# Attention scores as 64-row matmuls, two heads at a time in the two row halves of the array

## What was changed

In the first attention the scores of heads `2c` and `2c + 1` are issued together. Each matmul reads only the 64 rows of its head's half of `kT` and `qT`; the two heads alternate, head `e` into bank `e`. The group waits for both probabilities of the pair before, and is issued after odd heads.
In the layers the scores of units `u` and `u + 1` are issued together: the two mask matmuls over 128 rows, then four score matmuls over 64 rows that alternate between the halves and banks. They are issued after the turn of odd units, where before the scores of unit `u + 2` followed the turn of every unit `u`. Other engines' code is the same.

```diff
--- before.py
+++ after.py
@@ -852,15 +852,18 @@
                         ins = pe.transpose(B4[:, 1, t * P:(t + 1) * P], qk[s][:, t, INNER:INNER + P], ident[:, :])
                     ins.then_inc(aqT_ps[s], 1)
 
-                    def scores(hd):
-
-                        if hd >= 2:
-                            pe.wait_ge(ap_sb[s], ap_sb.at(k, hd - 2))
+                    def scores_of_pair(c):
+
+                        for e in range(2):
+                            if c:
+                                pe.wait_ge(ap_sb[s], ap_sb.at(k, 2 * c - 2 + e))
                         for kb in range(TILES):
-                            ins = pe.matmul(B4[:, hd % 2, kb * TOK:(kb + 1) * TOK],
-                                            kT[s][:, hd % 2, 0, kb * P:(kb + 1) * P], qT[s][:, hd // 2, :],
-                                            start=True, stop=True)
-                        ins.then_inc(as_ps[s], 1)
+                            for e in range(2):
+                                ins = pe.matmul(B4[:, e, kb * TOK:(kb + 1) * TOK],
+                                                kT[s][rows(e), e, 0, kb * P:(kb + 1) * P], qT[s][rows(e), c, :],
+                                                start=True, stop=True)
+                                if kb == TILES - 1:
+                                    ins.then_inc(as_ps[s], 1)
 
                     def values(hd):
 
@@ -877,11 +880,11 @@
                     yield
                     pe.wait_ge(aqT_sb[s], aqT_sb.at(k, 2))
                     pe.wait_ge(av_sb[s], av_sb.at(k, 0))
-                    scores(0)
+                    scores_of_pair(0)
                     for hd in range(HEADS):
                         yield
-                        if hd + 1 < HEADS:
-                            scores(hd + 1)
+                        if hd % 2 and hd + 1 < HEADS:
+                            scores_of_pair((hd + 1) // 2)
                         yield
                         values(hd)
                     for t in range(TILES):
@@ -916,20 +919,24 @@
                         transpose4(B4[:, 2 + part, :],
                                    qk[s][:, 0, part * INNER:(part + 1) * INNER]).then_inc(qkT_ps[s], 1)
 
-                    def scores(u):
-
-                        t, heads = unit(u)
-                        if u >= 2:
-                            pe.wait_ge(p_sb[s], p_sb.at(k, l * UNITS + u - 2))
+                    def scores_of_units(u):
+
+                        t, _ = unit(u)
                         kk = keys(t)
-                        sc = B4[:, u % 2, :].rearrange("p (e n) -> p e n", e=2)
-                        pe.matmul(sc[:, :, kk], identb[:, :],
-                                  maskb[:, t, kk].unsqueeze(1).broadcast_to([P, 2, kk.stop - kk.start]),
-                                  start=True, stop=False)
-                        for e, hd in enumerate(heads):
-                            ins = pe.matmul(sc[:, e, kk], qT[s][:, hd // 2, t * P:(t + 1) * P],
-                                            kT[s][:, hd % 2, hd // 2, kk], start=False, stop=(e == 1))
-                        ins.then_inc(s_ps[s], 1)
+                        sc = [B4[:, e, :].rearrange("p (a n) -> p a n", a=2) for e in range(2)]
+                        for e in range(2):
+                            if u:
+                                pe.wait_ge(p_sb[s], p_sb.at(k, l * UNITS + u - 2 + e))
+                            pe.matmul(sc[e][:, :, kk], identb[:, :],
+                                      maskb[:, t, kk].unsqueeze(1).broadcast_to([P, 2, kk.stop - kk.start]),
+                                      start=True, stop=False)
+                        for a in range(2):
+                            for e in range(2):
+                                hd = unit(u + e)[1][a]
+                                ins = pe.matmul(sc[e][:, a, kk], qT[s][rows(e), hd // 2, t * P:(t + 1) * P],
+                                                kT[s][rows(e), e, hd // 2, kk], start=False, stop=(a == 1))
+                                if a == 1:
+                                    ins.then_inc(s_ps[s], 1)
 
                     def turn(u):
 
@@ -965,8 +972,7 @@
                     yield
                     pe.wait_ge(qkT_sb[s], qkT_sb.at(k, l * TILES * 2 + 1))
                     pe.wait_ge(qk_t[s], qk_t.at(k, l * TILES + 1))
-                    scores(0)
-                    scores(1)
+                    scores_of_units(0)
                     for u in range(UNITS):
                         yield
                         turn(u)
@@ -981,8 +987,8 @@
                         if u + 2 == TURN_AT:
                             yield
                             pe.wait_ge(qkT_sb[s], qkT_sb.at(k, l * TILES * 2 + 3))
-                        if u + 2 < UNITS:
-                            scores(u + 2)
+                        if u % 2 and u + 2 < UNITS:
+                            scores_of_units(u + 1)
                         if u:
                             yield
                             values(u - 1)
```

## The computation

```python
# first attention, per sequence; q, k l2-normalised
sim = einsum('bhid,bjd->bhij', q * rs, k * rs)      # rs = 4, d = 64
out = einsum('bhij,bjd->bhid', softmax(sim), v)
# each layer's attention; window of 64 keys before and at the query
sim = einsum('bhwid,bhwjd->bhwij', bq, bk)          # d = 64
sim = where(mask, -max, sim)
out = einsum('bhwij,bhwjd->bhwid', softmax(sim), bv)
```

## Where the time went without the edit

| | before |
|---|---|
| device time, median of 3 | 1493.67 us (1493.19 to 1495.45) |
| span of the profiled execution | 1491.3 us |
| TensorE matmul busy | 1321.9 us (89%), 8600 instructions |
| TensorE weight load busy | 1098.5 us (74%) |
| VectorE busy | 974.3 us (65%) |
| ScalarE busy | 800.1 us (54%) |
| GpSimd busy | 367.0 us (25%) |

### Profiler output for the unedited kernel

How to read it: one execution, slowest core, us unless ns; L and a number is a source line. 1 busy time by engine, 2 the same in 40 slices (tenths; PEclk the granted TensorE clock), 3 DMA queues, 4 the chain that set the end, 5 groups by cost and what they waited for, 6 DMA issues and landing times.

```text
span 1491.3 us, 24524 instructions
## 1 busy us (share of the span) xinstructions
PE 1321.9 (89%) x8600; PEld 1098.5 (74%) x8600; DVE 974.3 (65%) x2524; ACT 800.1 (54%) x2146; POOL 367.0 (25%) x213
## 2 busy tenths in 40 slices
PE   3989889899898998989989998999989999799996
PEld 2877778777677776877867777777777777687776
DVE  2387755867467764677656776477754777548774
ACT  1456644566346663566535665446644566445663
POOL 3133212322122222222222222222312222113220
PEclk9999999999999999999999999899999999999998
DMA  4000000000000000000000000000000000000000
GB/s 132 4 5 1 1 5 8 5 1 1 9 5 5 1 1 9 4 5 1 1 9 5 4 1 6 5 8 1 1 6 8 4 1 1 5 5 1 1 1 7
DMA packets 15342, 10.56 MB, mean 7 GB/s; under 512 B 3397, under 2 KB 14321, under 8 KB 15217
## 3 DMA queue, kind: packets, MB, share of 16 engines
q1 hardware_dynamic: 15217, 8.86, 2.0%
HBM read 6.76 MB, written 2.10 MB: 6 GB/s over the span
## 4 chain that ended last, share of the span: by engine, by line
PE 29%; issue 28%; DVE 24%; POOL 11%; ACT 6%; SPq 1%; POOLq 0%; DVEq 0%; ACTq 0%
POOL rn L355 6%; PE ps L930 4%; DVE t L665 4%; DVE t L666 4%; PE ps L860 4%; DVE qk L647 3%; PE ps L894 3%; PE ps L1016 3%; DVE ss L670 3%; PE ps L809 3%; POOL rn L344 3%; PE ps L873 2%; POOL rstd L335 2%; PE ps L826 2%; PE ps L1026 2%
## 5 line engine op out<-in xcount | busy, mean ns | idle before, releaser
L355 POOL TENSOR_TENSOR rn<-ss,halfpow 128x16 f32<-128x16 f32 x64 | 236.4, 3693 | 560.8 <-DVE ss L672 560.8
L480 ACT ACTIVATE pb<-ps,nmax 128x192 f32<-128x192 f32 (+1 forms) x512 | 196.4, 391 | 142.7 <-DVE nmax L700 124.4
L960 PE MATMUL ps<-v,pT 128*128 128x64 f32 x1536 | 200.6, 267 | 0.0
L960 PEld LDWEIGHTS ps<-v,pT 128*128 128x128 f32 x1536 | 195.9, 192 | 1.0
L335 POOL TENSOR_TENSOR rstd<-arg,halfpow 128x2 f32<-128x2 f32 x96 | 66.8, 696 | 471.5 <-DVE arg L557 366.7
L894 PE MATMUL ps<-wqkv_s,shT 128*128 128x512 f32 x384 | 179.2, 603 | 3.7 <-ACT shT L434 3.7
L930 PE MATMUL ps<-kT,qT 128*128 128x192 f32 (+1 forms) x1024 | 180.6, 301 | 0.0
L930 PEld LDWEIGHTS ps<-kT,qT 128*128 128x128 f32 x1024 | 154.6, 192 | 3.2
L700 DVE TENSOR_REDUCE nmax<-ps 128x2 f32<-128x256 f32 (+1 forms) x256 | 123.8, 487 | 50.4 <-PE ps L930 44.1
L947 PE MATMUL ps<-ident,pb 128*128 128x128 f32 x768 | 129.8, 278 | 9.7 <-DVE pT L729 3.8
L860 PE MATMUL ps<-qT,kT 128*128 128x256 f32 x512 | 132.8, 386 | 5.1 <-ACT kT L417 5.1
(11 more groups left out here) (106 smaller groups left out, 2296.8 us busy)
## 6 DMA issues: line engine op xcount, KB each, us to landing
xin<-in_L_attn_x_dram SPq DMA_DIRECT2D x16, 128.0 KB, 2.1
out_dram<-fin SPq DMA_DIRECT2D x16, 128.0 KB, 1.8
wqkv_s<-in_L_ffn_wqkv_dram SPq DMA_DIRECT2D x1, 1536.0 KB
sq<-in_L_ffn_w_dram SPq DMA_DIRECT2D x1, 682.0 KB
wo_s<-in_L_ffn_wo_dram SPq DMA_DIRECT2D x1, 512.0 KB
sq<-in_mask_dram SPq DMA_DIRECT2D x1, 256.0 KB
rot<-in_rot_dram SPq DMA_DIRECT2D x1, 256.0 KB
wq_s<-in_L_attn_Wq_dram SPq DMA_DIRECT2D x1, 256.0 KB
```

The lines of the kernel that those rows point to most:

```text
L355: pool.tensor_tensor(rn[s][:, t, :], ss[s][:, t, :], halfpow[:, 0:2 * HEADS], ALU.pow).then_inc(rn_ready[s], 1)
L480: ins = act.activation(pb[s][2 * t + u % 2][:, e, keys(t)], B4[:, u % 2, :].rearrange("p (e n) -> p e n", e=2)[:, e, keys(t)], ACT.Exp, bi ...
L960: ins = pe.matmul(B4[:, 3, hd * DH:(hd + 1) * DH], pT[s][u % 2][:, e, b, :], v8[s][:, b, hd * DH:(hd + 1) * DH], start=(b == 0), stop=(b = ...
```

## Measured

Run time went up by 17.2%.

The changed kernel takes 1751.27 us (1749.15 to 1753.7), against 1493.49 us before: the ratio is 1.1724, with a 95% interval of 1.1708 to 1.1741. It is 258 us slower.

The account below looks back on a forecast made before the run. The prediction took TensorE to set the pace where the change acts: 75% of a 100 us saving, minus 30 us for switching and 29 us for order, about 16 us faster, giving 1477 us, range 1415 to 1535 us.

Parts of the forecast that it names:

- The two row halves work at once: Score matmuls of both attentions: paired halves overlap, saving 84 to 125 us of TensorE's time, depending on whether weight loads overlap too.
- the prediction's caution that a weight load keeps its 0.1 us: TensorE's matmuls: a weight load costs some 0.1 us that 64 rows may not lower; narrow layer scores then save nothing.
- The way into the halves and back: TensorE at each of 192 pairs: putting the array into halves and back costs time, 30 us taken in the sum.
- the bound: Switching into halves and back: at most one matmul's latency beyond its pace, 0.17 us each way, up to 65 us.
- the middle: Switching into halves and back over 192 pairs: the value taken in the forecast sum, 30 us.
- The coarser order: Scores of unit u+1 issued one step later: some 96 places show 0.3 us each beyond the other stream's filling, 29 us.
- 75% of a saving: TensorE's time: 75% of a 100 us saving counts, since part falls where TensorE waits anyhow.
- The strongest way to the other side: Halves do not overlap, or each switch costs its full bound while later scores stall both streams: about 1530 us.

## Review

### Why the prediction was wrong

The forecast was 1477 us, within 1415 to 1535 us; the kernel took 1751.27 us. The main cause is the order in which TensorE issues the scores in the layers' attention. A pair takes both score banks and is issued behind the turn of unit 1, 3 or 5, so the scores of units 2, 4 and 6 come one turn later than before. With the new order alone, and all 128 rows read in every score matmul, the kernel took 1778.74 us, 286 us more than before; with the change in the layers alone it took 1759.5 us, 267 us more.

**The two row halves work at once: right.** The prediction took a score instruction in pairs at half its pace where the loads allow it. Take off the 0.19 us for the way back to whole rows, which the trace of a kernel with single 64-row groups shows behind 256 and 128 columns alike. Then eight instructions of 256 columns take 1.06 - 0.19 = 0.87 us, 0.11 us each, against 0.22 before; of 192 columns (0.85 - 0.19) / 8 = 0.08 us against 0.16; of 128 columns (0.64 - 0.19) / 8 = 0.06 us against 0.11. All three are halves, so the prediction's caution that a weight load keeps its 0.1 us was not needed: the loads overlap too. The Trainium skill, "TensorE: Matmul & The Clock Gate", Part 3, says that matmuls in distinct row groups run at the same time; the trace agrees.

**The way into the halves and back: the bound was right, the middle too small.** The prediction bounded it by 0.17 us each way, 0.34 us. With the old order and 64-row matmuls one after another the kernel took 1608.87 us, and its timeline shows 0.39 us per excursion in the first attention and 0.28 us in the layers. The pairs go there 192 times: 64 x 0.39 + 128 x 0.28 = 61 us, where the prediction's bound was 65 and its middle 30. So the middle was half of what was measured, but that is 31 us of a miss of 274.

**The coarser order: this step failed.** The prediction said that at 96 places 0.3 us would show beyond what the other stream fills, 29 us. The runs showed 286 us, 3.0 us at each place, ten times as much. (The kernel with the order alone has the first attention's new order as well, which no run took by itself.) With one late unit at a time, unit 2, 4 or 6, the kernel before became 36, 73 and 70 us slower.

The prediction took the scores to be late by one short step and the other stream as a filler. But in TensorE's fixed order the other stream's long steps can stand between two turns, and the scores of units 4 and 6 now come behind them. The trace of the kernel before has the distance: the scores of unit 2 come 0.6 us later on average, those of unit 4 by 1.6 and those of unit 6 by 3.9 us, up to 6.1 us where a projection of 3.5 us lies between. Over the 96 places that is 194 us of lateness, of which the prediction let 29 show. Alone, a late unit cost 1.1, 2.3 and 2.2 us a place; why all three together cost 3.0 us was not settled. The scores issued early had hidden the maximum (0.49 us) and the two activations (0.39 us each) behind other work; now they come after it, and TensorE reaches a turn whose probabilities are not there. The banks are not the reason everywhere: before unit 4 the kernel before too has both banks taken, by transposes of the second tile, and only the place behind the turn is new. All engines have a fixed order over both streams, so what stands behind the late unit on an engine is late as well. In the changed kernel VectorE waits 316.3 us for scores instead of 44.1, and in one place the other stream's feed-forward left TensorE idle for 3.90 us, because its gate stood behind the late exponential on ScalarE. Two runs fit a pace set by the late unit's own path: with the pair's scores issued one turn earlier 76 us came back (1675.59 us), and with VectorE taking the other stream's step before the late maximum the kernel became slower (1764.39 us), though VectorE's wait for scores fell to 172.3 us. ScalarE's order has a part in it: with one copy taken before the late exponential the kernel took 1714.06 us, 37 us less. How much of the 3.0 us goes through it was not settled, and no run fitted TensorE's own order to the new places of the scores.

**The clock: left out of the prediction.** The mean granted clock fell from 0.98 to 0.89. Between the two levels of 1.0 and 0.5 that is (1 - 0.98) / 0.5 x 1491 = 60 us and (1 - 0.89) / 0.5 x 1752 = 385 us at 1.2 GHz. Summed over windows of 1 us of the trace, TensorE is idle for 169 us before and 328 us after, and busy at the low clock for 42 and 331 us. The span grew by 261 us, of which 328 - 169 = 159 us are idle time and 102 us busy time. Work at half the clock takes twice the time where TensorE sets the pace, so an estimate of what the clock took is up to (331 - 42) / 2 = 145 us, and the busy time grew by less because the halves save some. So the clock is at most somewhat over half of the loss, and it is a consequence: with the arithmetic and the rows as before, the new order alone already brought it down to 0.92. That it counts was shown by filling gaps. With two idle matmuls of 512 columns before 96 turns the clock rose to 0.940 and the kernel became 19 us faster: TensorE's idle time stayed at 329 us, and its busy time at the low clock fell to 186 us. With four it took on 111.7 us of work for 5 us more time. The size of the clock's share stays an estimate.

**The first attention: the saving was mostly off the path.** The prediction counted 75% of a saving. With the change in the first attention alone, 28 us of TensorE's busy time are saved and the kernel takes 1489.87 us against 1492.87 us, a tenth of it: TensorE, sooner done, is idle 24 us longer, 12.7 us of it waiting for the exponential. Pairing the first two units of each layer attention, 32 places at which no other unit moves, took 1495.96 us, 2 us more than before, though a pair takes 0.10 us less of TensorE's time. Issuing the first two heads of the first attention as before and pairing the others gave 1486.72 us, 0.37% faster than the kernel before.

The strongest way to the other side that the prediction named was 1530 us; it priced a full cost of switching and a stall, but neither a delay of several microseconds nor the clock.

### What to carry to other kernels

Before pairing operations to use two halves of an engine, count the buffers: if the pair takes both banks of a double buffer, nothing is left in flight, and the time that the double buffer hid (here maximum and exponential) comes back at every pair. Price each excursion into the row halves (0.28 to 0.39 us here) against the time that overlap saves: 1.74 us of scores halved left 0.48 us of TensorE's time, 0.90 us left 0.10 us. Then ask whether TensorE will only wait longer for what comes next, as it did here with most of it.

When a step is issued later in a kernel with fixed orders over two streams, do not price it at its own length, but read in the trace before how far apart the old place and the new one are, with the other stream's work between them. Here the three units came 0.6, 1.6 and 3.9 us later, which cost 1.1, 2.3 and 2.2 us a place alone and 3.0 us with all three. Test such a delay alone, with the arithmetic unchanged, and look at the granted clock as soon as TensorE begins to have gaps.

### What the runs showed of the hardware that was not expected

Weight loads of 64 rows in the two halves overlap as the matmuls do: eight instructions of 128 columns, each with its own load, take 0.45 us without the way back, 0.06 us each, although value matmuls of only 64 columns over whole rows do not go below about 0.1 us. Going from whole rows to half rows and back costs 0.20 and 0.19 us around 256-column scores. And matmuls without use can pay: two at each of 96 places, with the granted clock at 0.940 instead of 0.89, took 19 us off the changed kernel.
